# Cross attention: key chunks copied to the scratch one by one around the shift rows, and key stack loads issued before query stack loads

### What does this kernel compute?

```python
q = layernorm(x) @ Wq + bq                 # (8, 256, 128)
k, v = split(ctx_768 @ Wkv + bkv)          # (8, 1601, 128) each
s = einsum("bqhd,bkhd->bhqk", q, k) / sqrt(8)
x = x + softmax(s) @ v @ Wo + bo
```

### Which lines change?

SyncE copies the first three chunks of the key parts to the scratch one at a time, as GpSimd finishes each, before it stores the shift rows of step 9. It copies the fourth behind those. It then copies the queries, waits for the key copies and for the end of the part's scores, issues the key loads of the first half, waits for the query copies, and issues the query loads. Each key chunk is three DMAs, so `k_bounced` now counts 12 for an example instead of 3, and its expected values are changed wherever it is awaited. In the self attention stage, which prepares the first example, only the semaphore is merged. The second half too loads keys ahead of queries.

```diff
@@ self attention, SyncE
                     for c, (lo, hi) in enumerate(CHUNKS):
                         sp.wait_ge(early.k_split, c + 1)
-                        bounce_parts(sp, early.k_scr[:, :, lo:hi], early.kparts[:, :, lo:hi], 1,
-                                     early.k_bounced if c == 3 else early.chunks_bounced)
+                        bounce_parts(sp, early.k_scr[:, :, lo:hi], early.kparts[:, :, lo:hi], 1, early.k_bounced)
...
-                    sp.wait_ge(early.chunks_bounced, 3 * BOUNCES * 16)
-                    sp.wait_ge(early.k_bounced, BOUNCES * 16)
+                    sp.wait_ge(early.k_bounced, 4 * BOUNCES * 16)
@@ cross attention, SyncE
-            def bounce():
-                wait(sp, stacked, T_.now("stacked"))
-                sp.sem_inc(passed, 1)
-                sp.wait_ge(k_split, T_.up("kchunk", 4))
-                bounce_parts(sp, k_scr, kparts[:], 1, k_bounced)
+            def bounce_keys(chunks):
+                for lo, hi in chunks:
+                    sp.wait_ge(k_split, T_.up("kchunk"))
+                    bounce_parts(sp, k_scr[:, :, lo:hi], kparts[:, :, lo:hi], 1, k_bounced)
+
+            def bounce_queries():
                 sp.wait_ge(q_split, T_.up("batch"))
                 bounce_parts(sp, q_scr, qparts[:], 0, q_bounced)
-                sp.wait_ge(q_bounced, T_.up("dma", BOUNCES * 16))
-                sp.wait_ge(k_bounced, T_.now("dma"))
...
             def load_half(half):
 
                 T_.up("stacked", 4 * 16)
-                for which in range(2):
-                    load_operand(which, half, stacked)
+                load_operand(1, half, stacked)
+                if half == 0:
+                    sp.wait_ge(q_bounced, T_.up("dma", BOUNCES * 16))
+                load_operand(0, half, stacked)
...
+                if r == 0 and not last:
+                    wait(sp, stacked, T_.now("stacked"))
+                    sp.sem_inc(passed, 1)
+                    bounce_keys(CHUNKS[:3])
                 if prep_item(r, M_STEP, first, last):
                     store_m(PREP_AT[(r, M_STEP)][1])
                 T_.up("step", KT)
                 if r == 0 and not last:
-                    bounce()
+                    bounce_keys(CHUNKS[3:])
+                    bounce_queries()
+                    sp.wait_ge(k_bounced, T_.up("kdma", K_BOUNCED))
                     sp.wait_ge(st_full, 2 * T_.now("step"))
                     load_half(0)
```

More of the change, by code:

```diff
@@ L383, in __init__ @@
         self.k_scr = nc.dram_tensor("b_k_scratch", [P, NP, SKV], BF16, kind="Internal").ap()
-        self.ones_set, self.half_stacked, self.chunks_bounced = sem("b_ones_set"), sem("b_half_stacked"), sem("b_chunks_bounced")
+        self.ones_set, self.half_stacked = sem("b_ones_set"), sem("b_half_stacked")
         self.var_ready, self.rstd_ready, self.xn_ready = sem("b_var_ready"), sem("b_rstd_ready"), sem("b_xn_ready")
@@ L1134, in cross_attention @@
                    own_pool=4 * 2 + 2, mneg=4, vchunk=4, placed=2, out=1)
-        DMA_B = BOUNCES * 16
+        DMA_B, K_BOUNCED = BOUNCES * 16, 4 * BOUNCES * 16
         block = ctx.enter_context(nc.Block())
@@ L1187, in prologue @@
             def prologue():
-                for name, by in (("batch", 1), ("kchunk", 4), ("dma", DMA_B), ("stacked", 4 * 16)):
+                for name, by in (("batch", 1), ("kchunk", 4), ("dma", DMA_B), ("kdma", K_BOUNCED), ("stacked", 4 * 16)):
                     T_.up(name, by)
@@ L1224, in split_k @@
             def split_k():
-                wait(pool, k_bounced, T_.now("dma"))
+                wait(pool, k_bounced, T_.now("kdma"))
+                T_.up("kdma", K_BOUNCED)
                 for c in range(4):
@@ L1255, in prologue @@
             def prologue():
-                for name, by in (("batch", 1), ("kchunk", 4), ("dma", DMA_B)):
+                for name, by in (("batch", 1), ("kchunk", 4), ("dma", DMA_B), ("kdma", K_BOUNCED)):
                     T_.up(name, by)
@@ L1381, in item @@
                     if g == 3:
-                        T_.up("kdma", BOUNCES * 16)
+                        T_.up("kdma", K_BOUNCED)
                     nc.scalar.activation(kf[:, g % 2, 0:hi - lo], prep[:, 0:hi - lo], ACT.Identity, bias=bk[:])
@@ L1418, in prologue @@
             def prologue():
-                for name, by in (("kchunk", 4), ("kdma", DMA_B), ("batch", 1), ("dma", DMA_B), ("vchunk", 4), ("half", 2)):
+                for name, by in (("kchunk", 4), ("kdma", K_BOUNCED), ("batch", 1), ("dma", DMA_B), ("vchunk", 4), ("half", 2)):
                     T_.up(name, by)
```

### What did one profiled run look like?

One profiled execution on the slowest core, in us unless ns is written; L12 is line 12 of the kernel. 1 busy time (PEld: TensorE's weight loads), 2 busy tenths in 40 slices (PEclk: granted clock), 3 DMA queues, 4 the chain that ended last, 5 costly groups with the idle time before them and its releaser, 6 DMA issues. The chain is left out here.

```text
span 1686.5 us, 29040 instructions
## 1 busy us (share of the span) xinstructions
PE 1451.8 (86%) x10917; PEld 735.4 (44%) x10941; DVE 1077.7 (64%) x2029; ACT 919.7 (55%) x1996; POOL 563.7 (33%) x695
## 2 busy tenths in 40 slices
PE   1577768798989898989899897899999998899998
PEld 1344435233333333333333332566666666544443
DVE  4755543777778686868687781666566654565554
ACT  0223324376777677767778683455555555343433
POOL 4201012030303021120303000788788887233331
PEclk9977878699999899989999995999999999899999
DMA  4222225313232324242323200000000000000001
GB/s 98 62 66 49 54 61 115 67 72 58 69 66 47 99 50 103 50 103 50 103 50 94 45 2 12 1 1 1 1 1 1 1 1 1 7 21 20 21 20 35
DMA packets 76974, 75.01 MB, mean 44 GB/s; under 512 B 12196, under 2 KB 66340, under 8 KB 75940
## 3 DMA queue, kind: packets, MB, share of 16 engines
q1 hardware_dynamic: 76836, 73.16, 19.1%
HBM read 42.47 MB, written 30.16 MB: 43 GB/s over the span
## 5 line engine op out<-in xcount | busy, mean ns | idle before, releaser
L1302 DVE TENSOR_REDUCE b_chunk_max<-psum 128x2 f32<-128x800 f32 x502 | 483.6, 990 | 135.2 <-PE psum L1503 118.2
L1430 ACT ACTIVATE b_prob<-psum 128x512 f32<-128x512 f32 (+1 forms) x832 | 452.9, 595 | 148.2 <-PE psum L1543 132.8
L1543 PE MATMUL psum<-q_stack,k_stack 50*128 50x256 bf16 (+1 forms) x1664 | 288.1, 284 | 29.3 <-ACT b_prob L1430 20.9
L1503 PE MATMUL psum<-k_stack,q_stack 48*128 48x400 bf16 x1004 | 252.1, 350 | 40.4 <-DMA k_stack<-b_k_scratch 35.3
L1513 PE MATMUL psum<-b_prob,b_v_aug 128*32 128x256 f32 (+1 forms) x3328 | 281.1, 411 | 0.0
L1543 PEld LDWEIGHTS psum<-q_stack,k_stack 50*128 50x128 bf16 (+1 forms) x1664 | 103.7, 97 | 213.8 <-ACT b_prob L1430 171.1
L1703 POOL TENSOR_SCALAR c_prob<-c_prob,c_rec 128x128 f32<-128x128 f32 (+1 forms) x256 | 192.5, 771 | 9.2 <-POOL c_kT L1712 8.6
L2118 DVE TENSOR_TENSOR e_hg<-e_gl,e_gate 128x512 f32<-128x512 f32 x124 | 123.3, 1017 | 88.6 <-PE psum L2166 84.0
L1821 ACT ACTIVATE c_prob<-psum,c_mneg 128x128 f32<-128x128 f32 (+1 forms) x256 | 104.3, 419 | 136.2 <-DVE c_mneg L1763 136.2
L1786 DVE SCALAR_TENSOR_TENSOR c_turned<-psum,c_bias,c_tab 128x256 f32<-128x256 f32 x256 | 106.1, 476 | 112.2 <-PE psum L1919 112.2
L2058 ACT ACTIVATE e_gl<-psum,b1T 128x512 f32<-128x512 f32 x124 | 85.2, 687 | 127.6 <-PE psum L2161 123.8
(11 more groups left out here) (236 smaller groups left out, 1947.8 us busy)
## 6 DMA issues: line engine op xcount, KB each, us to landing
k_stack<-b_k_scratch SPq DMA_DIRECT2D x32, 600.4 KB, 10.3
b_k_scratch<-b_kparts SPq DMA_DIRECT2D x7, 1200.8 KB, 4.4
b_k_scratch<-b_kparts SPq DMA_DIRECT2D x7, 800.5 KB, 6.1
b_ctxT<-in_ctx SPq DMA_DIRECT2D x8, 600.4 KB, 12.0
e_w<-in_L_ffn_re_w SPq DMA_DIRECT2D x62, 64.0 KB, 1.9
a_scratch<-a_parts SPq DMA_DIRECT2D x16, 192.0 KB, 2.2
q_stack<-b_q_scratch SPq DMA_DIRECT2D x32, 96.0 KB, 2.2
b_k_scratch<-b_kparts SPq DMA_DIRECT2D x7, 400.2 KB, 6.8
```

Of the source, the lines that this page charges most:

```text
L1302: nc.vector.tensor_reduce(out=chunk_max[:, half, q, pair:pair + 3:2, c], in_=max_banks(v)[:, :, 0:w], axis=AX.X, op=ALU.max).then_inc(max_ ...
L1430: nc.scalar.activation(prob[0:k, buf, par * 2 * T:(par + 1) * 2 * T], st_bank(par)[0:k, :], ACT.Exp, scale=HD ** -0.5).then_inc(exp_done, 1)
L1503: last = nc.tensor.matmul(max_banks(T_.now("unit"))[:, k, 0:hi - lo], qst[rows, h, q * P:q * P + P], kst[rows, h // 2, lo:hi], start=True, ...
L1543: last = nc.tensor.matmul(st_bank(par)[0:k, (hh // 2) * T:(hh // 2) * T + T], kst[rows, h // 2, n * P:n * P + k], qst[rows, h, :], start=T ...
```

### What were the times without the change?

| What | Value |
|---|---|
| Time, median of 3 runs | 1686.01 us (1679.49 to 1686.58) |
| The profiled execution's own time | 1688.64 us |
| Its span | 1686.5 us |
| PE (TensorE) busy | 1451.8 us, 86% of the span |
| DVE (VectorE) busy | 1077.7 us, 64% |
| ACT (ScalarE) busy | 919.7 us, 55% |
| 320 to 1030 us (cross attention): PE, DVE, ACT busy | 637.48, 532.76, 522.82 us of 710 |
| PE idle before the units (L1503), ended by the load of the key stack | 35.3 us, 7 times |
| PE idle ended by the shift rows (`q_stack<-b_mparts`) | 19.0 us, 34 times (both PE queues together) |
| Landing of DMAs that write or read the key scratch | 2.8 / 6.9 / 17.2 us (least, median, most) |
| Granted TensorE clock, mean | 0.93 |

### What did the forecast say?

The prediction took TensorE to bound the cross attention loop. From 1686 us it took 30 us of key stack stall and 5 us of slow clock, giving 1651 us, range 1638 to 1669.

### What happened to the run time?

The edit saved 2.7% of the run time.

The kernel after the change takes 1640.59 us (median of 4 runs, 1636.88 to 1645.27), against 1685.99 us before: the ratio is 0.973, with a 95% interval of 0.9704 to 0.9756. That is 45.4 us less. The profiled execution took 1639.81 us, with a span of 1637.7 us; the mean granted clock rose from 0.93 to 0.955.

A forecast was written before the change was run, and what follows sets the result against it.

The forecast's parts named there:

- TensorE bounds the stage, so its stall counts in full: Cross attention: TensorE is the busiest engine, so all 7 x 4.3 = 30 us gained lies on its path.
- The copies, not the last readers of the stack, held the loads back, and they would go 3.5 to 5 us earlier: Cross attention key loads: score tiles finish about 9 us earlier; loads can go at 463 to 465 instead of 468.17.
- 4.3 us of each 5.0 us of stall would go: TensorE's key stack wait, once in each of seven examples: 4.3 us gained each, 7 x 4.3 = 30 us.
- A third to a half of the slow clock would be saved, 4 to 6 us: After the stall, clock 0.86 over 12 us lost 1.7 us an example; shorter stalls save another 4 to 6 us.
- More, smaller packets and nine more issues would be hidden: Key copies on the DMA queue: more, smaller packets and nine more issues should be hidden, adding nothing to the time.
- The way to a slower kernel: shift rows stuck behind the third chunk: Shift rows queue behind third chunk's copies; TensorE waits 12.8 us each in seven examples: 1741 us; slower: 0.02.

### Why was the prediction right, and which term was too small?

**The main cause.** Once in each of seven examples TensorE stood still for the key stack, 5.0 us on average, and ran on at half clock for some time afterwards. The change lets the key loads go 5.1 us earlier (7.1 us after the shift rows instead of 12.1 us), which removes 33.4 of the 35.3 us of stall in the profiled run. Measured: 45.4 us, from 1685.99 to 1640.59 us. The other 12 us, known to some 4.5 us, are put down to slow clock. The two profiled runs, 48.8 us apart, show where it goes: up to the issue of the last stack loads the kernel gains 44.4 us, 11.0 us more than the stall, and in the last example, which has no such stall, another 3.5 us. Shown by putting the stall back: with all the changed copies kept and only the stack loads held for five more steps, the stall was 38.0 us, the half clock came back and the ratio to the kernel before was 1.0018. The 3.5 us of the last example stayed gained in that kernel; what causes them is open.

**TensorE bounds the stage, so its stall counts in full.** Right. The forecast of 1651 us, range 1638 to 1669, rested on it. With the loads held by eight steps instead of five, 30.1 us more of stall made the kernel 31.4 us longer.

**The copies, not the last readers of the stack, held the loads back, and they would go 3.5 to 5 us earlier.** Right, just past that range: 5.1 us. The three query issues took 1.43 us behind one small chunk instead of the 3.10 us that the forecast allowed for.

**4.3 us of each 5.0 us of stall would go.** A little low; 4.8 us went. The key loads' landing did not suffer from the query copies beside them (10.1 us for 10.3 us). The query loads did end last, as forecast, in 10.3 us, and own the 1.9 us that are left.

**A third to a half of the slow clock would be saved, 4 to 6 us.** This is the term that was mis-sized. It measured 12 us, some 11 of them behind the stalls: 1.6 to 1.8 us an example. A fraction was taken of the loss as if a shorter stall had a proportionally shorter dip of the granted clock. In fact the stalls left are at most 0.5 us, and no dip is seen between 336 and 966 us of the profile after, where before every one of the seven stalls had one. That the full loss of 1.7 us an example, read behind one stall, comes close to what was measured is luck. That stall had the shortest dip of the seven; over 14 us behind each of them the granted clock fell short by 21 us of full clock in all, 3.0 us an example. But this shortfall cost only 11 to 12 us of time, so a shortfall of the granted clock is not the time lost; why it costs so little was not tested. The missing 7 us (12 - 5) and the 3.4 us more of stall (33.4 - 30) make up the 10 us between 1651 and 1641 us.

The Trainium skill, page "TensorE: Matmul & The Clock Gate", section "HAM oscillation — how this bites in real kernels", describes the same pattern: a wait for a DMA inside a loop lets the clock fall, so the next tile starts slowly every time. The trace agrees: matmuls of 0.34 us take 0.51 us right behind the 6.05 us stall at 569.8 us.

**More, smaller packets and nine more issues would be hidden.** Right, but only by their place. With all four chunks copied behind the shift rows the kernel took 1701.59 us, ratio 1.0094, and the stall was 52.5 us; with three large copies in the same place and the loads freed in the same way it was 0.9901 and 22.7 us. The Trainium skill, page "DMA: Bandwidth & Descriptors", section "Rules for kernel authors", advises coalescing many small transfers into one large transfer. By that rule twelve chunk copies should be slower than three large ones. The trace agrees on the rate, 253 GB/s for the twelve chunk copies and 373 GB/s for the three large ones; but three quarters of the chunk copies run in a stretch where the DMA engines were 1% busy before, and the order outweighs the rate.

**The way to a slower kernel: shift rows stuck behind the third chunk.** It did not happen. The third chunk's copies are issued 4.6 us ahead of the shift rows (445.25 and 449.84 us) and land in about 3 us, before the shift rows are issued. TensorE's waits for the shift rows grew from 7.1 to 9.9 us in all, none longer than 1.5 us, a small cost that the sum did not have.

**Which half of the change did it.** With the copies ahead of the shift rows alone, and the key loads still behind the query loads, the ratio was 0.9805 and the stall 10.7 us. With the loads alone freed, it was 0.9901 and 22.7 us. Neither needs the other to pay, but the early copies are worth about twice as much, 33 us against 17 us.

### What carries over to other kernels?

When a load waits for a chain of copy, landing and reload, look for the pieces of the copy that are ready early, and issue them in the order in which they become ready; on an in-order queue an unrelated store in front of them is part of the chain. Splitting a transfer costs bandwidth, so split only what then moves into an idle stretch: the same split with no earlier start made this kernel slower than no split at all. On a stage that TensorE bounds, price a stall at its length plus what the slow clock behind it costs (here 5.0 us and 1.6 to 1.8 us), and expect the second term to go entirely when the stall does. Read the granted clock behind every stall and not behind one, and do not take its shortfall for time: here it was twice the time lost.

### What did the runs show of the hardware?

The slow stretch behind a stall depends little on the stall's length. Stalls of 5.4 us and 9.7 us (38.0 / 7 and 68.1 / 7) cost alike beyond their length: behind the second one of each kernel six microseconds ran at a granted clock of 0.50 and 0.53, near 1.2 GHz of 2.4, and in seven examples the longer ones cost 31.4 us more for 30.1 us more of stall. The granted clock can fall inside a stall, as it did 8 us before the end of the longer one. Short stalls do not behave uniformly: with only the loads freed, a stall of 1.75 us at 565.9 us and one of 2.48 us at 740.3 us had no dip behind them; with only the copies moved, one of 1.31 us at 728.6 us had one, of 0.71 over six microseconds. What decides between them stays open.

A half clock can also last while TensorE is busy. In the last example of the kernel before, the granted clock stays at 0.50 for 37.6 us from 1016 us on, through the change to the next stage, behind a wait of 1.54 us, though TensorE is busy for 19.94 of the first 20 us. In the kernel after, the same work behind a wait of 1.52 us has 6.8 us of it, and 13.7 us at the change to the next stage.

While the same 2.4 MB of key parts go to the scratch, the DMA engines move 373 GB/s with three DMAs and 253 GB/s with twelve, whose rows are 800 bytes long (both stretches hold some query copies too); the DMA engines are busy all the time in both (shares of 0.96 and 1.04). Issuing is not free, and its cost varies: three query copies took 3.10 us to issue behind three large key copies, 1.43 us behind one chunk, and 1.74 us behind twelve chunk copies, of which six had not landed. What sets the time stays open.
